# Statistics and weight passes in front of VectorE's waits in the attention, and router logits in fp16 parts

**Profile.** One profiled execution on the slowest core, in us unless ns is written; L12 is line 12 of the kernel. 1 busy time (PEld: TensorE's weight loads), 2 busy tenths in 40 slices (PEclk: granted clock), 3 DMA queues, 4 the chain that ended last, 5 costly groups with the idle time before them and its releaser, 6 DMA issues.

```text
span 1813.0 us, 45039 instructions
## 1 busy us (share of the span) xinstructions
PE 1663.3 (92%) x16182; PEld 1372.7 (76%) x16183; DVE 1314.6 (73%) x2636; ACT 831.7 (46%) x1634; POOL 711.8 (39%) x622
## 2 busy tenths in 40 slices
PE   3468888999999999979998999999999999999997
PEld 2446555676676676659997888899999999999886
DVE  2559878889989989868768877655555555555686
ACT  2135445455555555535553566444444444444442
POOL 1176576667767767633203675000000000000476
PEclk9779988999999999969999999999999999999998
DMA  7041201000000000022351676211111111111466
GB/s 215 26 129 35 85 25 44 21 38 20 19 20 19 19 38 19 19 98 91 114 181 65 210 266 205 71 47 52 46 46 46 52 46 48 50 46 46 140 199 177
DMA packets 101182, 142.20 MB, mean 78 GB/s; under 512 B 9720, under 2 KB 87880, under 8 KB 100680
## 3 DMA queue, kind: packets, MB, share of 16 engines
q1 hardware_dynamic: 92392, 118.87, 20.5%
q0 software_dynamic: 7872, 21.51, 3.7%
q10 hardware_dynamic: 832, 0.64, 0.1%
HBM read 87.62 MB, written 53.36 MB: 78 GB/s over the span
## 4 chain that ended last, share of the span: by engine, by line
PE 47%; DVE 4%; issue 2%; POOL 2%; DMA 1%; ACT 0%; POOLq 0%; DVEq 0%; SPq 0%; ACTq 0%
PE f_ps L1392 7%; PE f_ps L1394 7%; PE f_ps L1393 7%; PE f_y L1406 7%; PE f_y L1405 7%; PE f_y L1404 7%; POOL f_arena L1884 2%; PE f_t L1356 1%; DVE f_hl L1578 1%; PE f_logits L1363 1%; DVE f_hh L1576 1%; DMA out_dram<-f_arena 1%; PE f_pairs L1373 1%; DVE wr L1097 0%; DMA f_arena<-y_rows,slot 0%
## 5 line engine op out<-in xcount | busy, mean ns | idle before, releaser
L749 POOL TENSOR_TENSOR wr<-wr,head_of 128x1312 f16<-128x1312 f16 x130 | 305.6, 2370 | 142.0 <-DVE wr L816 142.0
L1485 ACT ACTIVATE f_hf<-f_ps,b1T_r,scale_r 128x256 f32<-128x256 f32 x384 | 195.7, 559 | 303.9 <-PE f_ps L1394 303.9
L1884 POOL DMA_INDIRECT f_arena<-y_rows,slot x82 | 86.2, 1051 | 601.5 <-DMA y_rows<-f_out 572.8
L1485 ACT ACTIVATE f_hf<-f_ps,b1T_s,scale_s 128x256 f32<-128x256 f32 (+1 forms) x336 | 168.8, 555 | 196.4 <-PE f_ps L1394 133.6
L1392 PE MATMUL f_ps<-f_xh,wr 128*128 128x256 f16 x768 | 209.3, 273 | 0.2 <-issue 0.2
L1404 PE MATMUL f_y<-wr,f_hh 128*128 x768 | 209.3, 273 | 0.0
L1394 PE MATMUL f_ps<-f_xh,wr 128*128 128x256 f16 x768 | 209.3, 273 | 0.0
L1406 PE MATMUL f_y<-wr,f_hl 128*128 x768 | 209.3, 273 | 0.0
L1393 PE MATMUL f_ps<-f_xl,wr 128*128 128x256 f16 x768 | 209.3, 273 | 0.0
L1405 PE MATMUL f_y<-wr,f_hh 128*128 x768 | 209.3, 273 | 0.0
L1392 PE MATMUL f_ps<-f_xh,w1s 128*128 128x256 f16 (+1 forms) x672 | 182.0, 273 | 7.6 <-DVE f_xl L1569 7.6
(11 more groups left out here) (287 smaller groups left out, 3758.9 us busy)
## 6 DMA issues: line engine op xcount, KB each, us to landing
f_arena<-in_L_ffn_W_r_dram SPq DMA_DIRECT2D x64, 512.0 KB, 5.0
slot_rows<-wr SPq DMA_DIRECT2D x16, 784.0 KB, 3.4
f_rows<-slot_rows SPq DMA_DIRECT2D x48, 256.0 KB, 2.7
y_rows<-f_out SPq DMA_DIRECT2D x48, 256.0 KB, 2.2
wr<-in_L_ffn_W_s_dram SPq DMA_DIRECT2D x16, 512.0 KB, 4.3
wr<-in_txt_dram SPq DMA_DIRECT2D x2, 2048.0 KB, 14.1
part_rows<-f_out SPq DMA_DIRECT2D x15, 256.0 KB, 2.2
f_arena<-part_rows SPq DMA_DIRECT2D x15, 256.0 KB, 4.1
```

Of the source, the lines that this page charges most:

```text
L749: last = g.tensor_tensor(kbd[q][:, part], qk[q][:, 1, part].unsqueeze(1).to_broadcast([P, HG, SEQ]), head_of[:].unsqueeze(2).to_broadcast( ...
L1485: last = act.activation(hf[p % 2][:, j2, 0:cols], pair[p][:, j2, 0:cols], ACT.Gelu, bias=bias_of(2 * p + j2), scale=scale[:, 1:2])
L1884: g.indirect_dma_start(y[q][:, b], None, T["y"][:, :], bass.IndirectOffsetOnAxis(ap=T["slot"][:, which, t:t + 1], axis=0), bounds_check=NT ...
```

**Timings so far.**

| | before |
|---|---|
| median of three runs | 1812.04 us |
| the profiled execution's own time, its span | 1814.76 us, 1813.0 us |
| busy share of the span: TensorE, VectorE, ScalarE, GpSimd | 92%, 73%, 46%, 39% |
| attention's loop, 450 to 550 us: TensorE, VectorE busy, granted clock | 97.14 us, 90.53 us, 1.00 |
| attention, unrolled part, 250 to 350 us: the same | 87.32 us, 87.00 us, 0.91 |
| experts' first units, 800 to 850 us: the same | 49.38 us, 46.67 us, 1.00 |
| experts, 850 to 950 us: the same | 100.00 us, 72.93 us, 1.00 |

**Computes.**

```python
h = tok(x, W)                                    # 32 x 36 x 256
h = concatenate([h, txt], axis=1)                # 32 x 164 x 256
h = h + attn(layernorm(h), Wq, bq, ..., Wo, bo)  # 16 heads of 16, causal
u = layernorm(h)
xn = rmsnorm(u)
shared = sum over 2 shared experts of gelu(xn*g_s @ W1_s + b1_s) @ W2_s + b2_s
scores = sigmoid(u @ centroids)                  # 256 x 8
top-2 of scores, gates = top2 / scores.sum()
routed = sum over the two of gate * (gelu(xn*g_r @ W1_r + b1_r) @ W2_r + b2_r)
out = h + u + shared + routed
```

**Modification.** Two things are changed. In the attention, VectorE's statistics of a finished batch and its passes over the shared weights come before the residual and the division of the step, not at its end; the weight passes now lie in even steps only (largest in 0 to 14, scales in 20, low parts in 22 to 36), the high parts on ScalarE in odd ones, 40 steps are unrolled instead of 20, and the loads of the weights follow. In the experts, the centroids are split in two fp16 parts too, and a logit is three fp16 products instead of one in fp32. The pairs 0 to 5 take for that the parts that the shared experts' tiles have anyway; the other 15 pairs are turned as before, two units later, and get a high part from ScalarE and a low part from VectorE. The normalizing of pairs has a new order, and the scores and counts come one unit earlier.

```diff
@@ -79,7 +79,7 @@
...
     FIELDS = (("h2", TT * D), ("stats", TT * 6), ("gap", TT), ("mean", TT), ("a", TT), ("ms", TT), ("r", TT), ("ar", TT), ("opa", TT),
-              ("nma", TT), ("inv_r", TT), ("minus_half", TT), ("cent", KD * EXPERTS), ("b2s", SHARED * D))
+              ("nma", TT), ("inv_r", TT), ("minus_half", TT), ("cent", KD * EXPERTS), ("cent16", KD * EXPERTS), ("b2s", SHARED * D))
     SIZE = sum(n for _, n in FIELDS)
...
@@ -92,6 +92,7 @@
...
         self.cent = view["cent"].rearrange("p (k e) -> p k e", k=KD)
+        self.cent16 = view["cent16"].bitcast(F16).rearrange("p (n k e) -> p n k e", n=2, k=KD)
         self.b2s = view["b2s"].rearrange("p (s d) -> p s d", s=SHARED)
...
@@ -501,11 +502,12 @@
...
         PARTS = [(e, part) for e in range(SHARED) for part in range(Weights.PARTS)]
-        FIND_AT, SCALE_AT, HIGH_AT, LOW_AT = len(PARTS), len(PARTS) + 2, len(PARTS) + 3, len(PARTS) + 4
-        UNROLLED = -(-(LOW_AT + len(PARTS)) // 4)
+        FIND_AT = 2 * len(PARTS)
+        REDUCE_AT, SCALE_AT, HIGH_AT, LOW_AT = FIND_AT + 2, FIND_AT + 4, FIND_AT + 5, FIND_AT + 6
+        UNROLLED = -(-(LOW_AT + 2 * len(PARTS) - 1) // 4)
 
         def of_step(s, at):
-            return PARTS[s - at] if isinstance(s, int) and at <= s < at + len(PARTS) else None
+            return PARTS[(s - at) // 2] if isinstance(s, int) and s >= at and (s - at) % 2 == 0 and s < at + 2 * len(PARTS) else None
         QUADS = (slice(0, 4), slice(4, 8))
...
@@ -788,7 +790,7 @@
...
                         g.tensor_tensor(hb_p[u // 2][:], patch_row(b), bo[0:NPATCH], ALU.add).then_inc(S["hb_ready"], 1)
-                    if isinstance(s, int) and s == FIND_AT + 1:
+                    if isinstance(s, int) and s == REDUCE_AT:
                         W.reduce(g)
...
@@ -919,22 +921,25 @@
...
                         largest_text(s)
+                    if g == 1 and reached(b, 2):
+                        statistics(b - 2)
+                    if live and of_step(s, 0):
+                        W.largest(dve, *of_step(s, 0))
+                    if live and isinstance(s, int) and s == FIND_AT:
+                        dve.wait_ge(S["second_in"], 32)
+                        W.find_largest(dve)
+                    if live and isinstance(s, int) and s == SCALE_AT:
+                        W.find_scales(dve)
+                        link(dve.tensor_scalar(V.cent16[:, HI], V.cent, T["scale_s"][:, 5:6], None, ALU.mult))
+                        link(dve.scalar_tensor_tensor(V.cent16[:, LO], V.cent, T["scale_s"][:, 5:6], V.cent16[:, HI], ALU.mult, ALU.subtract))
+                    if live and of_step(s, LOW_AT):
+                        W.low(dve, *of_step(s, LOW_AT))
                     if g == 0 and reached(b, 2):
...
                         x_low(b + 1, (u // 2 + 1) % 2)
-                    if g == 1 and reached(b, 2):
-                        statistics(b - 2)
-                    if live and of_step(s, 0):
-                        W.largest(dve, *of_step(s, 0))
-                    if live and isinstance(s, int) and s == FIND_AT:
-                        W.find_largest(dve)
-                    if live and isinstance(s, int) and s == SCALE_AT:
-                        W.find_scales(dve)
-                    if live and of_step(s, LOW_AT):
-                        W.low(dve, *of_step(s, LOW_AT))
                     if not live and u == 0:
...
@@ -959,20 +964,23 @@
...
                     sp.dma_start(rest.rearrange("(p q) d -> p (q d)", p=P), zeros[:, 0:rest.shape[0] * D // P]).then_inc(S["rest_zeroed"], 16)
-                W.load(sp, 1, False)
+                W.load(sp, 1, False, (0, 1))
                 by_batch = T["h2_patch"].rearrange("(p b n) d -> b p n d", b=BATCH, n=PB)
...
                     sp.dma_start(by_batch[b], h2_p[b % 2][:]).then_inc(h2_stored[b % 2], 16)
+                SECOND = {9: (0, 1), 10: (2,), 11: (3,)}
                 for b in range(BATCH):
...
                     if b == 0:
+                        W.load(sp, 1, False, (2, 3))
+                    if b == 4:
                         W.load(sp, 0, True)
-                    if b in (4, 5):
-                        W.load(sp, 1, True, range(2 * (b - 4), 2 * (b - 4) + 2))
+                    if b in SECOND:
+                        W.load(sp, 1, True, SECOND[b])
                 for par in range(2):
...
@@ -989,13 +997,13 @@
...
 
-    def __init__(self, nc, ctx, A, T, which, w1, w2, count, raw):
+    def __init__(self, nc, ctx, A, T, which, w1, w2, count, raw, router=None):
         sb = lambda n, s, d=F32: ctx.enter_context(nc.sbuf_tensor(n + which, s, d))
         self.A, self.which, self.w1, self.w2, self.count = A, which, w1, w2, count
-        self.scale, self.b1, self.raw = T["scale" + which], T["b1" + which], raw
+        self.scale, self.b1, self.raw, self.router = T["scale" + which], T["b1" + which], raw, router
         self.top = sb("top", [P, self.PARTS * count])
         self.gain, self.gains = sb("gain", [P, KD]), sb("gains", [P, KD])
-        self.pair, self.big, self.big_all, self.power = (sb(n, [P, c]) for n, c in (("pair", KD), ("big", 3), ("big_all", 3), ("power", 3)))
+        self.pair, self.big, self.big_all, self.power = (sb(n, [P, c]) for n, c in (("pair", KD), ("big", 4), ("big_all", 4), ("power", 4)))
 
...
@@ -1051,6 +1059,8 @@
...
         dve.tensor_reduce(big[:, 1:2], top[:, KD * count:], AX, ALU.max)
+        other = self.b1[:] if self.router is None else self.router.rearrange("p k e -> p (k e)")
+        dve.tensor_reduce(big[:, 3:4], other, AX, ALU.max, apply_absolute_value=True)
         self.link(dve, dve.tensor_reduce(big[:, 2:3], self.b1[:], AX, ALU.max, apply_absolute_value=True))
...
@@ -1069,6 +1079,9 @@
...
         dve.tensor_scalar(scale[:, 3:4], big_all[:, 1:2], 2.0 ** 13, None, ALU.mult)
+        if self.router is not None:
+            dve.tensor_scalar(scale[:, 5:6], big_all[:, 3:4], 2.0 ** 13, None, ALU.mult)
+            dve.tensor_scalar(scale[:, 6:7], power[:, 3:4], 2.0 ** -13 / X_SCALE, None, ALU.mult)
         link(dve.scalar_tensor_tensor(scale[:, 4:5], power[:, 1:2], 2.0 ** -27, power[:, 2:3], ALU.mult, ALU.mult))
...
@@ -1127,8 +1140,14 @@
...
     FIRST_PAIR_OUT = DIRECT
-    SCORE_UNIT = (PAIRS + 1) // 2
-    COUNT_UNIT = 14
+    FLOW = 6
+    SCORE_UNIT = SHARED * (FLOW - 1)
+    COUNT_UNIT = SCORE_UNIT + 3
+    MADE = {0: (2, 3), 1: (6, 7), 2: (8, 9, 4), 3: (10, 11, 5), 4: (12, 13), 5: (14, 15), 6: (16, 17), 7: (18, 19), 8: (20,)}
+    FIRST_MADE = (0, 1)
+    ORDER = list(FIRST_MADE) + [k for m in sorted(MADE) for k in MADE[m]]
+    nth = lambda k: ORDER.index(k) + 1
+    assert sorted(ORDER) == list(range(PAIRS))
     blocks_of = lambda k: range(2 * k, min(2 * k + 2, TT))
...
@@ -1188,7 +1207,7 @@
...
         order_i, start_i, padded_i = table((EXPERTS,), I32), table((NT,), I32), table((EXPERTS,), I32)
-        xT = table((4, P))
+        yh, yl = (table((KD * TILE // 2,)).bitcast(F16).rearrange("p (k c) -> p k c", k=KD) for _ in range(2))
         pair = [ctx.enter_context(nc.psum_tensor(f"f_ps{i}", [P, 2, TILE], F32)) for i in range(4)]
...
@@ -1349,28 +1368,31 @@
...
                     else:
-                        pe.wait_ge(S["xn_ready"], t + 1)
+                        pe.wait_ge(S["xn_ready"], nth(t))
                     for k in range(KD):
...
 
-                def logits(k):
-                    pe.wait_ge(S["xT_ready"], k + 1)
+                def logits(k, high, low):
                     for n, t in enumerate(blocks_of(k)):
+                        own, rows_of = l_ps[:, t * EXPERTS:(t + 1) * EXPERTS], slice(n * P, (n + 1) * P)
                         for c in range(KD):
-                            mm = pe.matmul(l_ps[:, t * EXPERTS:(t + 1) * EXPERTS], xT[:, KD * n + c, :], V.cent[:, c, :], start=c == 0, stop=c == KD - 1)
+                            pe.matmul(own, high[:, c, rows_of], V.cent16[:, HI, c, :], start=c == 0, stop=False)
+                            pe.matmul(own, high[:, c, rows_of], V.cent16[:, LO, c, :], start=False, stop=False)
+                            mm = pe.matmul(own, low[:, c, rows_of], V.cent16[:, HI, c, :], start=False, stop=c == KD - 1)
                     mm.then_inc(S["logits_done"], 1)
 
-                def point(k):
-                    if 1 <= k <= PAIRS:
-                        logits(k - 1)
-                    if k < PAIRS:
-                        pe.wait_ge(S["xn_ready"], k + 1)
-                        for n, t in enumerate(blocks_of(k)):
+                def point(q):
+                    if 1 <= q <= PAIRS - FLOW:
+                        pe.wait_ge(S["pair_low"], q)
+                        logits(FLOW + q - 1, yh, yl)
+                    if 0 <= q < PAIRS - FLOW:
+                        pe.wait_ge(S["xn_ready"], nth(FLOW + q))
+                        for n, t in enumerate(blocks_of(FLOW + q)):
                             for c in range(KD):
```

(72 more changed lines are left out.)

**After the run.** The edit saved 0.89% of the run time.

| | before | after |
|---|---|---|
| median | 1811.56 us (4 runs) | 1793.56 us (4 runs, 1793.08 to 1796.29) |
| ratio to before, 95% interval | | 0.9911 (0.9897 to 0.9926) |
| span of the profiled execution | 1813.0 us | 1791.3 us |
| VectorE's shift begins step 10 | 207.75 us | 195.28 us |
| step 20 | 333.62 us | 291.35 us |

A step is taken to begin with VectorE's shift of the scores, an instruction on 128x1024 elements (`L854` before, `L856` after). The lead is how much earlier than the kernel before the kernel after gets to a place.

A forecast was written before the change was run, and what follows sets the result against it. VectorE was taken to set the pace in the attention, TensorE in the experts' first units. Terms 7 + 14 + 1 + 7 = 29 us, a few lost to moved waits, gave 1785 us, range 1772 to 1800.

The forecast's parts named there:

- what VectorE gives back there: Experts' first units: fifteen new VectorE passes of about 0.65 us and the third pair in units 2 and 3; about 5 us.
- Statistics in a wait of 0.26 us: Attention, odd steps: statistics (0.41 us) run in VectorE's 0.26 us wait for the attended values; 30 batches, about 7 us.
- Sixteen weight passes in the waits of even steps: Attention: passes over shared weights (1.2 to 1.6 us each) mostly disappear before even steps' waits; 16 times about 0.9, 14 us.
- The reduction across partitions: Attention: the cross-partition reduction stalls both engines once (VectorE waits 7.6 us) and only moves; counted as 1 us gained.
- The fp16 logits: Experts' first units, TensorE the bound: cheaper logits and 24 fewer turns save 12 us, VectorE gives back 5; net 7 us.
- the crowding of unit 3: Experts: the third pair in units 2 and 3, counted with the new VectorE passes in about 5 us given back.
- The strongest way to the other side: VectorE behind in units 2 to 5, TensorE idle with dropped clock, attention's division delayed; about 1822 us; slower had 0.03.
- The other half of that way: Attention: the delayed division holds TensorE back; part of the slower case of about 1822 us, slower having 0.03.

**Why the attention paid as forecast and the logits did not.**

The time fell by 18 us where the forecast went from 1812 to 1785 us, 27 us (1811.56 to 1793.56 us, ratio 0.9911, 0.9897 to 0.9926). The main cause of the gain is VectorE's work moved into its own waits in the attention: with the new attention and the old experts the kernel took 1790.26 us, with the new experts and the old attention 1814.64 us, and the kernel before took 1809.65 us beside both. The step that failed is the experts, where the router's logits became fp16 products: a gain of 7 us was forecast, and a loss of 3 to 7 us was measured. The term that was too small is what VectorE gives back there, 5 us in the forecast and about 14 us in the trace.

**Statistics in a wait of 0.26 us: 7 us forecast, about 9 us measured.** This held (30 batches times 0.26 us is 7.8 us, where about 7 was put). The unrolled odd steps with statistics fell from 8.80 to 8.46 us (18 of them, 6.1 us), the 12 of the loop gave 2.8 us. The saving is a little above the wait of 0.26 us: before, the reciprocal began 0.42 us after the start of the 0.16 us instruction ahead of it, and now, in the unrolled steps, the statistics begin 0.08 us after that start.

**Sixteen weight passes in the waits of even steps: 14 us forecast at 0.9 us each; the sum held, the parts did not.** Steps 0 to 9 gained 12.5 us. The passes that look for the largest value in the steps 1 to 7 gave 7.5 us of it, 1.1 us each: they vanished in full, since the wait for the output projection, that for the attended values and that for the next input (1.4 us together) can hold 1.2 us. Statistics gave 1.0 us; the step in which the largest values are joined gave 2.2 us, and costs 0.7 us again at its new place in step 16; the remaining 1.7 us lie before step 1, where the pass of step 0 is mixed with a start that differs by up to 2.9 us between the traces of these kernels. The eight low passes gave only about 4 us. The forecast had asked only whether VectorE waits at the new place, not what GpSimd does there. They had cost 16.8 us above plain steps (94.4 us for the steps 12 to 19 against 4 x 10.6 + 4 x 8.8), more than their own length of 1.28 or 1.68 us; why was not tested. They still cost 12.9 us (97.7 us for the eight even steps 22 to 36 against 8 x 10.6). In the new place such a pass takes 3.31 to 3.40 us instead of 1.28 to 1.68. One starts at 330.11 us, just behind the start of GpSimd's second pass over the keys (at about 330.0 us, an estimate: half of the 4.69 us of both), and ends 1.09 us after that pass, not much less than the 1.28 us that it needs by itself. With that pass of GpSimd left out (the low parts of the keys are then old ones) it took 1.28 us at the same place, and the kernel 1779.97 us, 13.6 us less. So the pass was not slow, it was held; the hiding place in VectorE's program is the very time at which GpSimd works on the same memory. With the low passes alone put back behind the division, they took 1.28 us unhidden and the kernel 1790.13 us: the new place is no better than the old one for them.

The Trainium skill states this rule on its page "SBUF — State Buffer", in the section "SBUF: two separate sides": a VectorE instruction in a two-port mode, or one with two SBUF inputs if the GpSimd instruction reads SBUF, shares a port pair with GpSimd's instruction, and whichever starts first keeps it for the whole instruction. The traces agree: the low pass reads two operands of SBUF and was held (3.31 us instead of 1.28 us), while the pass for the largest value, with one, took its 1.21 us at 221.39 us beside GpSimd's work on the keys (218.94 to 223.63 us).

**The reduction across partitions moved and was not paid off: a gain of 1 us forecast, a loss of about 0.6 us measured.** GpSimd is away 6.05 us before and 6.94 us after an instruction of 0.39 us. The step in which the keys are missing grew by 12.1 us, the scales included, and the next by 0.55 us; in the kernel before it had grown by 10.4 us, and the step of the scales by 1.6 us.

**The fp16 logits: 12 us of TensorE saved, 5 us given back, was the forecast; TensorE did save 13 us, but all of it was given back.** The logits of a pair (two blocks of tokens) went from 0.82 to 0.31 us from start to start, and its four turns, which six pairs no longer need, cost 0.47 us: 15 pairs x 0.50 + 6 pairs x 0.97 is 13.3 us. Against that:

- TensorE's waits for VectorE and ScalarE from unit 0 to the beginning of unit 16 (a unit is one tile of tokens in one shared expert) rose from 6.9 to 18.4 us, 11.5 us more (1.42 us just before unit 0 is in both sums). Four of them, 1.44 us each, come from order alone: in even units VectorE made a pair's low part behind its finish of a tile, the step that scales and adds the tile's output. The finish waits for TensorE's own last products, after which TensorE stands for 0.75 us of finish and 0.68 us of low part. With the low part put ahead of the finish the kernel took 1786.90 us, 6.7 us less, and the waits in front of logits fell from 9.1 to 4.4 us. The forecast had counted VectorE's new passes by their length and not by where they stand in its queue.
- One, 2.98 us, comes from the crowding of unit 3, as forecast in kind: a third pair, statistics and two low parts. But its size is again GpSimd's: VectorE's six normalized blocks took 4.55 us beside three bias additions of GpSimd, and 2.02 us when these were cut to one column (the rest of the bias is then lacking); the wait fell to 0.44 us and the kernel took 1790.93 us.
- Before unit 2 TensorE waited 2.96 us where it had waited for nothing. VectorE sets the pace at the start of the experts' stage: it began the low part of the tokens that unit 2 needs 21.6 us after the start of unit 0 in the kernel before and 21.0 us in the kernel after, so TensorE's saved time in the units 0 and 1 had little use. I did not test this one; it is read from the two traces. In both, two of VectorE's instructions there took 1.74 and 1.49 us, where others of their kind take 0.75 and 0.48 us, while GpSimd added a bias.
- The granted clock was 0.78 from 791 to 798 us and 0.79 from 828 to 836 us, between TensorE's levels of 1.2 and 2.4 GHz, each time behind a wait of 3 us; the 48 products after the first took 6.94 us instead of 5.40, those after the second 6.75. That is 2.9 us more. In the kernel before, the granted clock was 1.00 from 809 to 850 us. With the second wait cut to 0.44 us the granted clock was 1.00 behind it too.

The longer waits and the clock sum to 14.4 us against the 13.3 us saved, a loss of 1.1 us; the traces show a loss of 1.9 us from unit 0 to unit 16, and of 2.8 us from unit 0 to the end. This is at the low end of the 3 to 7 us that the times gave; the rest is open. The strongest way to the other side that the forecast named (VectorE behind in the units 2 to 5, TensorE idle, its clock down) is what happened in this stage; it was only far from enough to outweigh the attention. The other half of that way, that the delayed division in the attention's even steps holds TensorE back, did not happen: even steps with a hidden pass took 10.6 us, as those without.

**What to carry to other kernels.**

A wait is a good place for work only if nobody else uses what that work needs at that moment: look at GpSimd's timeline in the same stretch before moving a VectorE instruction with two SBUF inputs there, or one like the normalizing of blocks here (4.55 us beside GpSimd, 2.02 us without). Look also for instructions that are longer than others of their kind, since a held instruction shows as long and not as late. Work taken from the bounding engine and given to another pays only if the new pass does not stand behind a wait of that queue for the first engine (6.7 us here). Price a stage by its worst unit, not by its mean.

**What the runs showed of the hardware that was not expected.**

Even a VectorE instruction with two SBUF inputs that is very small is stretched by the wait for GpSimd. The first of the scales' chain works on one element in each partition and took 1.87 us (0.16 us in the kernel before), until GpSimd's pass over the keys was done (305.42 + 4.70 = 310.12 us); the next one, with one SBUF input, took 0.17 us:

```profile
308.27 1.87 DVE L1073 SCALAR_TENSOR_TENSOR big_all_s<-big_all_s 128x1 f32<-128x1 f32 x1
310.17 0.17 DVE L1074 TENSOR_SCALAR big_all_s<-big_all_s 128x4 f32<-128x4 f32 x1
```

It also goes the other way: in the kernel before, GpSimd's first centring of an odd step took 1.59 us where it began beside a low pass (259.78 to 261.46 us), and 0.60 us beside none:

```profile
260.34 1.59 POOL L762 TENSOR_TENSOR wr<-wr,ln_mean 128x256 f32<-128x256 f32 x1
```

And a reduction over partitions costs GpSimd 13 us around 0.39 us of work, in two idle stretches that the profile calls issue, time in which it waited for nothing that the profile shows:

```profile
289.76 0.39 POOL L1048 PARTITION_ALL_REDUCE big_all_s<-big_s  x1 [6.05 <-issue]
297.09 4.70 POOL L751 TENSOR_TENSOR wr<-wr,head_of 128x1312 f16<-128x1312 f16 x2 [6.94 <-issue]
```
